# Host-transposed x, a DMA-spread row of deviations, and weights centred on the chip, in a fused attention and FFN block

## The diff under test

The first four sequences ("near") are handled as before. For the twelve others ("far") the host also hands over x transposed. Their reciprocal deviations go to a small DRAM tensor and come back by a second DMA, read by all 128 partitions, and VectorE multiplies the transposed x by that row. The mean is no longer subtracted there: instead the three attention weights have the mean over their input features taken out on the chip, at the start. The weights and the biases come in one DMA each. The FFN weight work of VectorE stands later in its steps, and the cast of the FFN weights on GpSimd one step later or more.

```diff
+    XT_LOADS = [(4, 8), (8, 12), (12, 16)]
...
+            def spread_rstd(b, u):
+                sp.wait_ge(rstd_ready, b + 1)
+                sp.dma_start(rstd_rows[b], rstd_all[:, u, LN1]).then_inc(rstd_stored, 16)
+                sp.wait_ge(rstd_stored, (b - NEAR + 1) * 16)
+                if b - NEAR >= 2:
+                    sp.wait_ge(xnT_scaled, b - NEAR - 1)
+                sp.dma_start(rstd_bc[:, u], rstd_rows[b].rearrange("p j -> (p j)").unsqueeze(0).to_broadcast([D, S])
+                             ).then_inc(rstd_bc_loaded[u], 16)
             load_x(0)
-            sp.dma_start(w_raw[:, 1, :], wk_in).then_inc(wqkv_loaded, 16)
-            load_x(1)
-            load_column(bq_col, bq_in, bq_loaded)
-            load_column(bk_col, bk_in, bk_loaded)
-            load_x(2)
-            load_column(bv_col, bv_in, bv_loaded)
-            for n in range(3, len(X_LOADS)):
+            sp.dma_start(b_raw[:], bqkv_in).then_inc(bqkv_loaded, 16)
+            for n in range(1, 5):
                 load_x(n)
+            load_xT(0)
+            load_x(5)
+            load_xT(1)
+            load_xT(2)
             sp.dma_start(wguT_int[:], wguT_in).then_inc(wgu_loaded, 16)
             sp.dma_start(wdT_int[:], wdT_in).then_inc(wd_loaded, 16)
+            for b in range(NEAR, NB):
+                spread_rstd(b, b % 2)
...
 # GpSimd, step_a
-                if not runs(i + 5, NB) and runs(i + 3, NB):
-                    pool.wait_ge(xn_ready, i + 4)
+                if is_far(i + 3):
+                    pool.wait_ge(rstd_stored, (i + 4 - NEAR) * 16)
...
 # ScalarE
-            act.dma_start(w_raw[:, 0, :], wq_in).then_inc(wqkv_loaded, 16)
-            act.dma_start(w_raw[:, 2, :], wv_in).then_inc(wqkv_loaded, 16)
+            act.dma_start(w_raw[:], wqkv_in).then_inc(wqkv_loaded, 16)
...
+            nc.scalar.activation(w_cen[:, 2, 0:D], w_raw[:, 2], ACT.Identity, bias=w_neg_mean[:, 2:3]).then_inc(w_v_centred, 1)
...
             def xnT_out(b, u):
-                if not runs(b, NB):
+                if not runs(b, NB) or is_far(b):
                     return
...
 # VectorE
+            def scale_xT(b, u):
+                if not is_far(b):
+                    return
...
+                dve.wait_ge(rstd_bc_loaded[u], (b - first) * 8 + 16)
+                dve.wait_ge(s_ps, b - 1)
+                nc.vector.tensor_tensor(xnT[:, u:u + 1].rearrange("d o (j p) -> d (o j) p", j=J),
+                                        xT_sb[:, bass.ds(b - NEAR, 1)].rearrange("d o (j p) -> d (o j) p", j=J),
+                                        rstd_bc[:, u].rearrange("d (p j) -> d j p", j=J), ALU.mult).then_inc(xnT_scaled, 1)
...
                 row_maxima(i + 1, 1 - u)
+                stats1(i + 6, u, range(0, 1))
+                score_maxima(i + 1, 1 - u)
+                stats1(i + 6, u, range(1, J))
+                exponent_bias(i + 1, 1 - u)
+                scale_xT(i + 3, 1 - u)
                 ffn_weight_parts(i)
-                normalise1(i + 4, u, range(0, 1))
-                score_maxima(i + 1, 1 - u)
-                normalise1(i + 4, u, range(1, J))
-                exponent_bias(i + 1, 1 - u)
-                stats1(i + 6, u)
                 ffn_weight_scalars(i)
...
+            def centre_weights():
+                dve.wait_ge(wqkv_loaded, 16)
+                nc.vector.tensor_reduce(w_sum[:], w_raw[:], AX.X, ALU.add).then_inc(w_summed, 1)
+                dve.wait_ge(w_summed, 1)
+                nc.vector.tensor_scalar(w_neg_mean[:], w_sum[:], -1.0 / D, None, ALU.mult).then_inc(w_mean_ready, 1)
+                dve.wait_ge(w_mean_ready, 1)
+                nc.vector.tensor_tensor(w_cen[:, 0:2, 0:D], w_raw[:, 0:2], w_neg_mean[:, 0:2].unsqueeze(2).to_broadcast([P, 2, D]),
+                                        ALU.add).then_inc(w_qk_centred, 1)
...
 # TensorE
             def transpose_xn(b, u):
-                if not runs(b, NB):
+                if not runs(b, NB) or is_far(b):
                     return
...
             def project(b, u):
-                pe.wait_ge(xnT_ready, b + 1)
+                pe.wait_ge(*xnT_of(b))
```

More of the change, by code:

```diff
@@ L4, with sandwich_block @@
 from functools import partial
-def sandwich_block(nc, x_in, wq_in, bq_in, wk_in, bk_in, wv_in, bv_in, wguT_in, wdT_in, out):
+def sandwich_block(nc, x_in, xT_in, wqkv_in, bqkv_in, wguT_in, wdT_in, rstd_rows, out):
     F32 = mybir.dt.float32
@@ L39, in sandwich_block @@
     X_LOADS = [(0, 1), (1, 2), (2, 4), (4, 8), (8, 12), (12, 16)]
+    NEAR = NB - xT_in.shape[1]
+    XT_LOADS = [(4, 8), (8, 12), (12, 16)]
     ctx = ExitStack()
@@ L61, in sandwich_block @@
         x1_sb = sb("x1_sb", [P, NB * J, D])
+        xT_sb = sb("xT_sb", [D, NB - NEAR, S])
+        rstd_bc = sb("rstd_bc", [D, 2, S])
         w_raw = sb("w_raw", [P, 3, D])
-        wqk_bias = sb("wqk_bias", [D, D + 1])
+        b_raw = sb("b_raw", [P, 3])
+        w_sum = sb("w_sum", [P, 3])
+        w_neg_mean = sb("w_neg_mean", [P, 3])
+        w_cen = sb("w_cen", [P, 3, D + 1])
+        wqk_bias = sb("wqk_bias", [D, D + 2])
         wcv_bias = sb("wcv_bias", [P, 2, D + 1])
-        bq_col = sb("bq_col", [D, 1])
         bq_scaled = sb("bq_scaled", [D, 1])
-        bk_col = sb("bk_col", [D, 1])
-        bk_scaled = sb("bk_scaled", [D, 1])
-        bv_col = sb("bv_col", [D, 1])
         wguT_int = sb("wguT_int", [D, 2, H], I32)
@@ L131, in sandwich_block @@
         x_loaded = [sem(f"x_loaded{n}") for n in range(len(X_LOADS))]
+        xT_loaded = [sem(f"xT_loaded{n}") for n in range(len(XT_LOADS))]
         wqkv_loaded = sem("wqkv_loaded")
-        bq_loaded = sem("bq_loaded")
-        bk_loaded = sem("bk_loaded")
-        bv_loaded = sem("bv_loaded")
+        bqkv_loaded = sem("bqkv_loaded")
+        w_summed = sem("w_summed")
+        w_mean_ready = sem("w_mean_ready")
+        w_qk_centred = sem("w_qk_centred")
+        w_v_centred = sem("w_v_centred")
         wgu_loaded = sem("wgu_loaded")
@@ L141, in sandwich_block @@
         wcv_ps = sem("wcv_ps")
+        row_bias_ps = sem("row_bias_ps")
+        row_bias_ready = sem("row_bias_ready")
         wqk_ready = sem("wqk_ready")
@@ L161, in sandwich_block @@
         xnT_ready = sem("xnT_ready")
+        rstd_stored = sem("rstd_stored")
+        rstd_bc_loaded = [sem("rstd_bc_loaded0"), sem("rstd_bc_loaded1")]
+        xnT_scaled = sem("xnT_scaled")
         qw_ps = sem("qw_ps")
@@ L209, in sandwich_block, with run_phase_a @@
         assert (A_LAST - A_FIRST) % 2 and (B_LAST - B_FIRST) % 2 and W_STEPS[-1] == A_END - 3 and A_END % 2
-        def run_phase_a(eng, step_a, first, before=None):
+        def run_phase_a(eng, step_a, first, before=None, after=None):
             for i in range(first, A_FIRST):
@@ L216, in run_phase_a @@
                 step_a(i, i % 2)
+                if after:
+                    after(i)
             with eng.Fori(0, A_LOOPS) as n:
@@ L233, in runs, with is_far, xnT_of @@
             return not isinstance(b, int) or 0 <= b < n
+        def is_far(b):
+            return not isinstance(b, int) or NEAR <= b < NB
+        def xnT_of(b):
+            return (xnT_scaled, b - NEAR + 1) if is_far(b) else (xnT_ready, b + 1)
         def tiles(b):
@@ L268, in load_x, with load_xT @@
                              x_view[:, lo:hi, :]).then_inc(x_loaded[n], 16)
-            def load_column(dst, src, done):
-                sp.dma_start(dst[:], src.rearrange("(d o) -> d o", o=1)).then_inc(done, 16)
-            load_x(0)
-            sp.dma_start(w_raw[:, 1, :], wk_in).then_inc(wqkv_loaded, 16)
-            load_x(1)
-            load_column(bq_col, bq_in, bq_loaded)
-            load_column(bk_col, bk_in, bk_loaded)
-            load_x(2)
-            load_column(bv_col, bv_in, bv_loaded)
-            for n in range(3, len(X_LOADS)):
+            def load_xT(n):
+                lo, hi = XT_LOADS[n]
+                sp.dma_start(xT_sb[:, lo - NEAR:hi - NEAR], xT_in[:, lo - NEAR:hi - NEAR]).then_inc(xT_loaded[n], 16)
+            def spread_rstd(b, u):
[6 more added lines that the diff above has]
+                             ).then_inc(rstd_bc_loaded[u], 16)
+            load_x(0)
+            sp.dma_start(b_raw[:], bqkv_in).then_inc(bqkv_loaded, 16)
+            for n in range(1, 5):
                 load_x(n)
+            load_xT(0)
+            load_x(5)
+            load_xT(1)
+            load_xT(2)
             sp.dma_start(wguT_int[:], wguT_in).then_inc(wgu_loaded, 16)
             sp.dma_start(wdT_int[:], wdT_in).then_inc(wd_loaded, 16)
+            for b in range(NEAR, NB):
+                spread_rstd(b, b % 2)
             def store(m, u):
@@ L329, in moments1 @@
             def moments1(b, u):
-                if not runs(b, NB):
+                if not runs(b, NB) or (isinstance(b, int) and b == 0):
                     return
@@ L385, in cast_ffn_weight @@
             def cast_ffn_weight(i):
-                if 1 <= i < 3:
+                if 2 <= i < 4:
```

(94 more changed lines are left out.)

## The program it belongs to

```python
def _layernorm(x, eps=1e-05):
    m, v = mean(x, -1), var(x, -1)
    return (x - m) / sqrt(v + eps)

x = L0_attn_x                                   # (16, 256, 128)
xn = _layernorm(x)
Q, K, V = xn @ Wq.T + bq, xn @ Wk.T + bk, xn @ Wv.T + bv
attn = softmax(Q @ K.T * 128 ** -0.5)
x = x + _layernorm(attn @ V)
h = silu(_layernorm(x) @ wg.T) * (_layernorm(x) @ wu.T)   # hidden size 384
x = x + _layernorm(h @ wd.T)
```

## Where the time went without the edit

| | |
|---|---|
| median of three runs | 118.38 us (118.12 to 120.41) |
| the profiled execution, its own time | 118.61 us |
| its span in the profile | 116.8 us |
| PE busy | 108.0 us (92%) |
| PEld (weight loads) busy | 96.9 us (83%) |
| DVE busy | 86.4 us (74%) |
| ACT busy | 83.1 us (71%) |
| POOL busy | 54.3 us (46%) |
| HBM read, written | 2.89 MB, 2.10 MB |

### Profiler output for the unedited kernel

One profiled execution on the slowest core, in us unless ns is written; L12 is line 12 of the kernel. 1 busy time (PEld: TensorE's weight loads), 2 busy tenths in 40 slices (PEclk: granted clock), 3 DMA queues, 4 the chain that ended last, 5 costly groups with the idle time before them and its releaser, 6 DMA issues.

```text
span 116.8 us, 2789 instructions
## 1 busy us (share of the span) xinstructions
PE 108.0 (92%) x732; PEld 96.9 (83%) x732; DVE 86.4 (74%) x301; ACT 83.1 (71%) x311; POOL 54.3 (46%) x125
## 2 busy tenths in 40 slices
PE   4999999999999999998989999999999999999910
PEld 4987999999999979977958769898989898989900
DVE  0499878888887998866897589677969696928450
ACT  4235697999999799899889998947474646464510
POOL 4363866456566636465535058952121212124350
PEclk9999999999999999999999999999999999999996
DMA  3699100000000000000000000002020202020431
GB/s 92 161 303 376 57 8 0 0 3 3 0 0 0 6 0 3 0 0 0 8 0 0 0 0 0 0 6 93 0 90 0 90 0 90 3 95 0 140 99 41
DMA packets 5662, 5.16 MB, mean 44 GB/s; under 512 B 784, under 2 KB 5520, under 8 KB 5648
## 3 DMA queue, kind: packets, MB, share of 16 engines
q1 hardware_dynamic: 5360, 4.85, 12.9%
q10 hardware_dynamic: 288, 0.13, 0.4%
HBM read 2.89 MB, written 2.10 MB: 43 GB/s over the span
## 4 chain that ended last, share of the span: by engine, by line
PE 75%; DVE 9%; ACT 5%; issue 4%; POOL 2%; POOLq 1%; DVEq 0%; ACTq 0%
PE bank_o L934 11%; PE bank_o L982 8%; PE bank_p L982 8%; PE bank_q L966 5%; PE bank_v L966 5%; PE bank_k L966 5%; PE bank_s L966 5%; PE bank_p L923 4%; PE bank_v L897 4%; PE bank_q L891 4%; PE bank_s L910 3%; PE bank_k L910 3%; PE bank_p L846 3%; PE bank_t L880 3%; PE bank_t L953 3%
## 5 line engine op out<-in xcount | busy, mean ns | idle before, releaser
L365 POOL TENSOR_TENSOR rstd_all<-var_all,minus_half 128x6 f32<-128x6 f32 (+1 forms) x24 | 28.4, 1182 | 3.9 <-ACT square_o L427 2.6
L934 PE MATMUL bank_o<-cv,pT 128*128 128x129 f32 x128 | 17.1, 276 | 0.5 <-ACT pT L465 0.5
L934 PEld LDWEIGHTS bank_o<-cv,pT 128*128 128x128 f32 x128 | 15.6, 191 | 1.0 <-ACT pT L465 0.9
L381 POOL TENSOR_TENSOR ve_y<-ms_y,eps_col 128x4 f32<-128x4 f32 (+1 forms) x8 | 1.6, 200 | 24.3 <-ACT square_y L513 24.2
L673 DVE TENSOR_TENSOR cv<-bank_v,wcv_bias 128x258 f32<-128x258 f32 x16 | 6.8, 425 | 8.2 <-PE bank_o L934 8.0
L438 ACT ACTIVATE square_x<-x_sb,neg_mean 128x128 f32<-128x128 f32 (+1 forms) x32 | 12.6, 405 | 0.2 <-DVE x_sb L682 0.2
L731 DVE SCALAR_TENSOR_TENSOR hid<-silu_g,bank_k 128x512 f32<-128x512 f32 x12 | 8.2, 685 | 5.7 <-ACT silu_g L503 5.5
L347 POOL TENSOR_TENSOR var_all<-ssq_x,d_eps_col 128x2 f32<-128x2 f32 x16 | 3.2, 201 | 19.5 <-ACT square_x L438 19.5
L982 PEld LDWEIGHTS bank_o<-wdT,hid 128*128 128x128 f32 x96 | 11.6, 192 | 0.3
L982 PE MATMUL bank_o<-wdT,hid 128*128 128x128 f32 x96 | 11.8, 275 | 0.0
L731 DVE SCALAR_TENSOR_TENSOR hid<-silu_g,bank_s 128x512 f32<-128x512 f32 x12 | 8.2, 683 | 4.5 <-ACT silu_g L503 4.2
(11 more groups left out here) (111 smaller groups left out, 285.3 us busy)
## 6 DMA issues: line engine op xcount, KB each, us to landing
x_sb<-in_L_attn_x SPq DMA_DIRECT2D x3, 512.0 KB, 5.6
out_x<-y_out SPq DMA_DIRECT2D x6, 256.0 KB, 2.1
wguT_int<-in_L_ffn_w_gate_upT SPq DMA_DIRECT2D x1, 384.0 KB, 6.9
out_x<-y_out SPq DMA_DIRECT2D x3, 128.0 KB, 1.7
x_sb<-in_L_attn_x SPq DMA_DIRECT2D x2, 128.0 KB, 2.8
x_sb<-in_L_attn_x SPq DMA_DIRECT2D x1, 256.0 KB, 3.1
wdT_int<-in_L_ffn_w_downT SPq DMA_DIRECT2D x1, 192.0 KB, 6.8
out_x<-y_out SPq DMA_DIRECT2D x2, 64.0 KB, 2.5
```

Source lines behind the costliest of these rows:

```text
L365: nc.gpsimd.tensor_tensor(rstd, var, minus_half[:, 0:var.shape[1]], ALU.pow).then_inc(rstd_ready, 1)
L934: last = nc.tensor.matmul(bank_o[u][:, j * (D + 1):(j + 1) * (D + 1)], pT[:, u, t, j * P:(j + 1) * P], cv[:, u, t, 1:D + 2], start=(t == 0 ...
```

## Expected

Phase A was taken as bound by TensorE in steps 1 to 7, by ScalarE and VectorE's chain in steps 8 to 12; 118.4 - 1.5 - 2.2 + 1.1 + 0.4 = 116.2 us, range 114.4 to 118.4.

## On the chip

The edit cost 25.1% of the run time.

The changed kernel takes 148.48 us (median of 10 runs, 147.08 to 149.54) against 118.56 us for the kernel before (118.12 to 120.41). The ratio is 1.2511, with a 95% interval of 1.246 to 1.2562: it is 25% slower. The ratio compares the fast runs of both kernels; the medians are over all runs.

A forecast was written before the change was run, and what follows sets the result against it.

The forecast's parts named there:

- Two transfers of about 2.2 us fit into two steps: Phase A, far sequences after the first: store and spread, about 2.2 us each, fit between a deviation and its use.
- Each sequence costs the latency of its own chain only: Phase A, far sequences: no stated term; implied by fitting two transfers into the two steps between a deviation and its use.
- The other side: Phase A: store and spread 3.3 us or more each, steps 3.6 us, not 3.08, total 121 us; slower by over 2%: 0.08.
- Steps 1 to 7 give 1.5 us: Phase A, TensorE-bound steps of 3.30 us: two transposes of normalised x go, saving 7 x 0.22 = 1.5 us.
- Steps 8 to 12 give 2.2 us: Phase A, steps held by ScalarE and VectorE's chain: from about 3.64 to 3.2 us each, saving 2.2 us.
- Centring the weights costs 0.4 us: Start: about 1 us more on VectorE, mostly in idle time, holds back the first weight product, costing 0.4 us.
- The loads delay the first far sequence, for 1.1 us: Start: loads end near 17 us, first store queues behind them, scaled x at 20 us, wanted at 18.9; costs 1.1 us.
- my terms without the transfers: Phase A and start: steps 1 to 7 save 1.5 us, steps 8 to 12 save 2.2, centring costs 0.4.

## Looking back

### Why the prediction was wrong

I had forecast 116.2 us; the kernel takes 148.5 us. The main cause is the store of each sequence's deviations in 128 pieces of 8 bytes, inside a loop that waits for it. It lands 5.4 us after issue, SyncE (the engine that issues the transfers) issues nothing else until then, and between the twelve far sequences there are eleven turns of 5.7 us in place of TensorE steps of 3.3 us. With 1 KB stored in 16 pieces of 64 bytes, and every wait kept, the kernel took 119.3 us.

- **Two transfers of about 2.2 us fit into two steps.** This is the step that failed. I took the landing from stores of the output, 128 KB with 1 KB for each partition, which land after 1.7 us. The store of 1 KB in 8-byte pieces took 2.7 us with no spread ahead of it and 5.4 us behind one; the spread (the load of that row into all 128 partitions, 128 KB) took 4.3 us. Size in bytes was the wrong guide: of a turn of 5.7 us, packets move for 1.6 to 2.4 us; for 3.8 us, from the last packet of a store to the first of the next spread, nothing moves. With 64-byte pieces that pause is 1.4 us.
- **Each sequence costs the latency of its own chain only.** This was implied by counting against two steps (6.2 us). SyncE issues store b+1 behind spread b, and spread b+1 behind the landing of that store. So a turn must fit into one step, and it was 5.75 us against 3.15 us. With the wait between store and spread taken away and both transfers kept (the spread then reads a row of x), the kernel took 118.95 us. With the store issued from ScalarE it took 128.7 us: the loop was then gone, but store and spread at 4.0 us each did not fit into two steps.
- **The other side.** I named this mechanism as the strongest rival, with 3.3 us for each transfer, steps of 3.6 us and 121 us, and gave slower 8%. The direction was there, the price was 2.6 us where it was 30. A store landing after 3.3 us would have made a turn of 3.7 us in the loop too, close to those 3.6 us; what was too low is the duration of the store, 5.4 us.
- **Steps 1 to 7 give 1.5 us.** They gave 0.9 us. Without the transfers a step took 3.15 us, not 3.08: the product with the values grew from 0.89 to 0.97 us when the two transposes ahead of it went.
- **Steps 8 to 12 give 2.2 us.** Without the transfers they took 15.85 us in place of 18.17 us, 2.3 us less. This held.
- **Centring the weights costs 0.4 us.** Measured at the first transposes of probabilities (11.90 us before), the new start cost 2.2 us in the changed kernel's profile and 3.6 us in that without transfers. In the latter TensorE went idle for 0.9 us ahead of the centred weights, and then ran at half speed: four products of 256 columns took 1.91 us in place of 1.03 us. Five more warm-up transposes brought the first attention step back by 2.7 us, and the kernel without transfers to 116.4 us; 0.9 us of cost remained. In the changed kernel TensorE was idle for 1.15 us ahead of the centred weights, and the granted clock was 0.51 from 7.8 to 11.2 us, which is the level of 1.2 GHz.
- **The loads delay the first far sequence, for 1.1 us.** They ended at 15.8 us, not 17 us, and the first store was not held up by them: it was issued at 14.91 us, when its deviations were ready (14.88 us in place of 12.7 us, by the late start). The scaling of that sequence was late all the same (22.1 us against 20 us), since the store took 2.7 us and the spread 4.4 us. With the 64-byte pieces, store and spread cost phase A 0.1 us in all.

Without the transfers, the kernel took 1.2 us less than the kernel before (117.47 against 118.70 us), and 2.5 us less with the longer warm-up (116.44 against 118.97 us); my terms without the transfers gave 3.3 us less. The 1.2 us are no gain in the work: in the profiles the last vector instruction started 0.4 us later than in the kernel before (113.32 against 112.90 us), and the last stores of the output landed after 1.6 us in place of 2.5 us. What the shorter steps gave, 3.2 us, the late start took, 3.6 us. With the longer warm-up that instruction started at 110.61 us, 2.3 us earlier than before. Half clock in phase A (granted 0.90 on average from 18 to 84.5 us) is a consequence: it went with the holes when the transfers went.

The Trainium skill (DMA: Bandwidth & Descriptors, Specifications) gives 512 bytes as the least size for full rate, with smaller ones done as read-modify-write. The runs here agree that the smallest pieces are dear, and show a step well below that size: pieces of 64 and of 8 bytes are both under it, and the store of the one landed after 2.6 us, that of the other after 5.4 us. Whether the size of the pieces, their number or the tile they come from makes the step is not shown.

### What to carry to other kernels

A transfer on a dependent path is priced by its latency as it will be issued: in its pieces, in its queue, behind what stands ahead of it. No landing time of a transfer with other pieces may stand in for it. If one engine stores, waits, loads and then does the same for the next tile, the whole turn must fit into one step, however many steps lie between producer and consumer. And where work is put ahead of TensorE's first product, look at the durations of the products behind it: here an idle stretch of 0.9 us came with half speed, and five more warm-up transposes undid it.

### What the hardware showed

- 1 KB stored to DRAM as 128 pieces of 8 bytes, median us to landing: 5.4 behind a spread of 128 KB, 4.0 behind one of 16 KB, 2.7 with no spread ahead of it (the first store; 3.1 for one issued from ScalarE at 17.89 us, with no load and no spread in flight). As 16 pieces of 64 bytes: 2.6 behind the spread of 128 KB and 1.3 with none ahead.
- After the last packet, where the DMA row shows nothing, the store with 8-byte pieces took 1.7 us to be reported, behind a spread (median, up to 3.5) and without one alike; with 64-byte pieces 0.5 us. Why the report comes so late no run shows.
- The spread issued once such a store has landed starts late too: its first packet moved 2.0 us after issue in the median, 0.95 us with the 64-byte pieces, and it landed after 4.3 us against 2.9 us. The last spread, with no store behind it, took 4.0 us as well, so it is not the store behind it that holds it up. Why it starts late no run shows.
- The spread, 128 reads of one row of 1 KB, moved at about 90 GB/s, where the loads of x reach 402 GB/s in a slice.
- In the kernel without the transfers an idle stretch of 0.9 us in the first 6 us, right behind 15 warm-up transposes, was followed by about 7 us of products at half speed. In that kernel's profile the granted clock reads 1.00 there; only the durations show it. With five more transposes there, at 0.13 us each in place of 0.23 us, the products ran at full speed.
